# Who writes the fp32 queries of the second attention: ScalarE behind its rounded ones, or VectorE

## The chip, the cores and the metric

The kernel runs on all eight cores of one Trainium2 chip. Each core takes one of the eight batch rows and computes it alone; nothing passes between cores. The metric is the device time in microseconds of the slowest core.

Each core has TensorE (matrix products and transposes into PSUM, eight banks of 128 partitions by 512 fp32), VectorE, ScalarE and GpSimd (work on elements), and SyncE, whose queue issues most DMAs. Every engine runs its own list of instructions in order and waits on semaphores where it needs another's result. In the profile they are PE (with PEld for its weight loads), DVE, ACT, POOL and SP.

## What is computed

One row is x of 512 tokens by 256, with a context of 64 tokens by 256. Four blocks follow each other, each on a layer-normalised x and added to x:

```python
x = x + _L0_xattn_ref(_layernorm(x), ctx_1024, ...)   # 16 heads of 16, relative position bias
x = x + _L0_ffn_ref(_layernorm(x), ...)               # 8 experts, the best one by a router
x = x + _L1_xattn_ref(_layernorm(x), ctx_1024, ...)   # the block in which the change lies
x = x + _L1_ffn_ref(_layernorm(x), ...)               # ternary weights, square of relu, low-rank side path
```

The second attention, cut to what matters:

```python
Q = query @ Wq + bq
K = key @ Wk + bk
V = value @ Wv + bv
scores = jnp.einsum('bhqd,bhkd->bhqk', Q, K) / jnp.sqrt(jnp.float32(HEAD_DIM))
attn = jax.nn.softmax(scores, axis=-1)
ctx = jnp.einsum('bhqk,bhkd->bhqd', attn, V)
return ctx @ Wo + bo
```

In the last block the two weight matrices are first made ternary: divided by a mean of absolute values per row, rounded, and held between -1 and 1.

## The kernel before

**Stages and chunks.** The 512 tokens are worked in two chunks of 256 (CH = 2, W = 256). Chunk 0 is the second half of the tokens, chunk 1 the first. Features lie on the partitions in two blocks of 128 (KT = 2), so that a query tile is 128 x 2 x 256.

**What sets the order.** The table PROGRAMS has one list of pieces for each engine, written out by hand, each as name/chunk; run() calls them in that order. For the names, l is the attention (0 or 1): x2 the transposed normalised x, q1 the queries, m1 the rounded scores for the row maxima, t1 the maxima transposed, s1 the scores, w1 the sums of the exponentials, v1 the weighted values, d1 the sums transposed and inverted, r1 the inverses turned back, o1 the output projection with the residual. Of the last block, g1, f1 and a1 find power-of-two scales, tf, tg, tw and tx make the ternary weights, sr their output scales, and on GpSimd ub spreads the parts of the side path's matrix (ubig, ascaled, a3h, a3l), n2b adds the output bias to x. HOMES names the PSUM bank or banks of each piece; q1/0 lies in bank pj, q1/1 in r1. A bank's `ready` semaphore counts TensorE's fillings of it, its `freed` semaphore the readers that are through.

**Two forms of the queries.** The queries are wanted twice. qb, rounded to bf16, serves a first pass of products (m1) of which only the row maxima are used. q32, in fp32, serves the scores themselves (s1). In both attentions ScalarE writes qb out of PSUM (rounded_q) and raises qb_ready; VectorE waits for qb_ready, writes q32 (queries), and raises the bank's `freed`, on which TensorE's scores wait. In the second attention the bias bq is added in the same step, one instruction for each block of 128 features, so two for a chunk: L593 on ScalarE and L893 on VectorE.

**Around them on VectorE.** Behind the chunk 0 maxima come va1 (values, L790 and L792), q1/0, then f1/0: a run of small instructions (L816 to L1042) whose last one writes un and releases GpSimd's piece ub. Then q1/1, the maxima of chunk 1 (L904), the reciprocals d1/0 (L915), the weight pieces tf/0 and tw/0 (each L1033 from fp32 to fp16 and L1034 in place), att in r1/0 (L923), srow in sr/0 (L1047) and the residual o1/0.

**Around them on ScalarE.** x2/0, q1/0, x2/1, yg/0 (four roundings of weights, L709), t1/0, q1/1, s1/0 (four exponentials, L609), w1/0, d1/0.

**Around them on GpSimd.** ub/0 (L514 to L525), n2b/1 (L493), both in one chain behind un; next it is wanted for n3a/0 (rstd, L476).

**Around them on TensorE.** x2/0 va1/0 q1/0 g1/0 m1/0 x2/1 f1/0 q1/1 t1/0 s1/0 m1/1 w1/0 d1/0 v1/0 t1/1 r1/0 s1/1 sr/0 o1/0 w1/1. The output projection o1/0 waits for att of VectorE, and uses banks pj and tp; sr/0 uses tp just ahead of it.

Of the kernel before, what the change touches and what calls it, by code (L numbers as in the profile page):

```python
# [22 lines left out]
ALU = mybir.AluOpType  # L23
ACT = mybir.ActivationFunctionType
# [11 lines left out]
KT = D // P  # L36
# [57 lines left out]
for _name, _width in dict(rw=KT * E, rb=E, gate=1, bq=KT, bk=KT).items():  # L94
# [43 lines left out]
    "dve": """  # L138
        k0/0 n0a/0 n0a/1 sa/0 n0b/0 n0b/1 ka0/0 m0/0 q0/0 a0/0 q0/1 va0/0 m0/1 g0/0 f0/0 d0/0 we0/0 r0/0 we1/0 o0/0
        n1a/0 d0/1 n1b/0 we2/0 r0/1 x1/0 ka1/0 o0/1 n1a/1 n1b/1 g/0 x1/1 st/0 a1/0 g/1 we3/0 b/0 e2/0 e3/0 n2a/0 b/1  # L140
        e2/1 n2b/0 e3/1 n2a/1 g1/0 n2b/1 m1/0 va1/0 q1/0 f1/0 q1/1 m1/1 d1/0 tf/0 tw/0 r1/0 sr/0 o1/0 n3a/0 d1/1 tg/0
        n3b/0 r1/1 x3/0 o1/1 n3a/1 l/0 n3b/1 tx/0 x3/1 c0/0 l/1 c1/0 c2/0 c3/0 c0/1 c1/1 c2/1 c3/1 ya/0 yb/0 ya/1 yb/1
    """,
    "pe": """
# [43 lines left out]
def cols(c):  # L188
    return slice(first_tile(c) * P, first_tile(c) * P + W)
# [59 lines left out]
def xattn_ffn(nc, x, ctxT, wq0, wk0, wkq1, wvo, rel, ew, eb3r, bvo, wfc, wp, u, vfb, con, out):  # L249
    es = ExitStack()  # L250
    with es:
# [140 lines left out]
        def place(name, c, i=0):  # L392

            b_ = homes(name, c)[i]
            return Place(bank[b_], ready[b_], freed[b_], turn(name, c, i))
# [168 lines left out]
        def _(act):  # L564
# [19 lines left out]
            def rounded_q(l):  # L584
                def piece(c):
                    act.wait_ge(place(f"q{l}", c).ready, place(f"q{l}", c).turn)
                    src = place(f"q{l}", c).psum[:].rearrange("p (k t) -> p k t", k=KT)
                    if l == 0:
                        act.activation(qb[l][:, :, cols(c)], src, ACT.Copy).then_inc(qb_ready[l], 1)
                    else:  # L590
                        act.wait_ge(ld_con, 16)
                        for m in range(KT):
                            ins = act.activation(qb[l][:, m, cols(c)], src[:, m], ACT.Identity, bias=bq_s[:, m:m + 1])  # L593
                        ins.then_inc(qb_ready[l], 1)
                return piece

            def maxima(l):
# [145 lines left out]
        def _(dve):  # L743
# [21 lines left out]
            def keys(l):  # L765
                def piece(c):
                    dve.wait_ge(place(f"ka{l}", c).ready, place(f"ka{l}", c).turn)
                    src = place(f"ka{l}", c).psum[:, 0:KT * S].rearrange("p (k s) -> p k s", k=KT)
                    if l == 0:
                        ins = dve.tensor_copy(kraw[l][:], src)  # L770
                    else:
                        dve.wait_ge(ld_con, 16)
                        ins = dve.tensor_tensor(kraw[l][:], src, bc(bk_s, 2, S), ALU.add)
                    ins.then_inc(place(f"ka{l}", c).freed, 1)
                    dve.wait_ge(ld_con, 16)
                    dve.wait_ge(place(f"ka{l}", c).freed, place(f"ka{l}", c).turn)
                    for half in range(2):
                        ins = dve.tensor_scalar(kd[l][:, :, half], kraw[l][:], c_s["smask"][:, half:half + 1], None, ALU.mult)  # L778
                        if half == 0:
                            ins.then_inc(kraw_ready[l], 1)  # L780
                    ins.then_inc(kd_ready[l], 1)
                return piece

            def values(l):
                def piece(c):
                    dve.wait_ge(place(f"va{l}", c).ready, place(f"va{l}", c).turn)
                    src = place(f"va{l}", c).psum[:, 0:D]
                    if l == 1:
                        dve.wait_ge(ld_b, 16)
                        link(dve.tensor_tensor(vbias[:], src, bvb, ALU.add))  # L790
                        src = vbias[:]
                    dve.tensor_tensor(vb[l][:], src.rearrange("p (a b) -> p a b", a=NP), bc(c_s["vmask"], 1, NP),  # L792
                                      ALU.mult).then_inc(vb_ready[l], 1)
                    if l == 0:
                        dve.wait_ge(vb_ready[l], 1)
                    dve.engine_nop().then_inc(place(f"va{l}", c).freed, 1)
                return piece
# [87 lines left out]
            def queries(l):  # L885
                def piece(c):
                    dve.wait_ge(qb_ready[l], c + 1)
                    src = place(f"q{l}", c).psum[:].rearrange("p (k t) -> p k t", k=KT)
                    if l == 0:
                        ins = dve.tensor_copy(q32[l][:, :, cols(c)], src)  # L890
                    else:
                        for m in range(KT):
                            ins = dve.tensor_scalar(q32[l][:, m, cols(c)], src[:, m], bq_s[:, m:m + 1], None, ALU.add)  # L893
                    ins.then_inc(place(f"q{l}", c).freed, 1)
                return piece

            def maxima(l):
# [172 lines left out]
            def result(ii):  # L1070
# [10 lines left out]
            run("dve", dict(  # L1081
                k0=tables, **scales(G_MOE, moe_maxima, moe_after),
                **scales(G_FFN, lambda: None, ffn_after),
                ka0=keys(0), ka1=keys(1), va0=values(0), va1=values(1), q0=queries(0), q1=queries(1), m0=maxima(0), m1=maxima(1),
                d0=inverses(0), d1=inverses(1), r0=attention(0), r1=attention(1), o0=residual(0), o1=residual(1),
                **{f"n{n}a": statistics(n) for n in range(4)}, **{f"n{n}b": normalised(n) for n in range(4)},
                x1=low_x(1), x3=low_x(3), g=route, b=chosen_bias, **{f"we{ep}": low_experts(ep) for ep in range(4)},
# [423 lines left out]
```

## Time and profile before

| | |
|---|---|
| median of 3 runs | 123.34 us (122.96 to 124.15) |
| the profiled execution | 123.45 us |
| its span on the slowest core, core 3 | 121.7 us |
| spans of the other seven cores | 117.4 to 120.9 us |
| busy on core 3: TensorE | 104.9 us (86%) |
| VectorE | 83.7 us (69%) |
| ScalarE | 67.5 us (55%) |
| GpSimd | 46.0 us (38%) |

The span runs from the first to the last instruction of a core; the rest of the execution's time lies around it. All later times count from the start of core 3's span. A busy share is an average over stages of quite different kinds, and a TensorE matrix product counts as busy until its modelled end, so the table does not say which engine a stage waits for. That is read from the chain of waits and from the rows in order of time. In such a row stand start and duration, the engine, the source line, what is written from what, and in brackets how long the engine was idle before it and who released it.

### The profile page before, as it was taken

The page shows a single profiled execution, that of the slowest core. Times are in us where ns is not written, and L with a number is a line of the kernel's source. Part 1 is how long each engine was busy: PE and PEld are TensorE (multiplying, and loading weights), DVE is VectorE, ACT ScalarE, POOL GpSimd, SP SyncE. Part 2 cuts the span into 40 slices and gives each one's busy share as a digit, 9 for nine tenths or more (in the row PEclk, how much of TensorE's full clock was granted, in tenths as well). Part 3 has the DMA queues.
Part 4 walks back from the last instruction along what each step waited for, and adds up shares of the span by engine and source line. Part 5 has one row for each costly group of instructions (what it writes and reads, how often), then busy time and mean ns, then how long its engine had stood idle before and what let it go on. Part 6 is the DMA issues. An engine that isn't in the chain of part 4 may idle for free.

```text
span 121.7 us, 2195 instructions; the slowest of 8 cores (117.4 to 121.7 us)
## 1 busy us (share of the span) xinstructions
PE 104.9 (86%) x751; PEld 64.1 (53%) x751; DVE 83.7 (69%) x226; ACT 67.5 (55%) x141; POOL 46.0 (38%) x70
## 2 busy tenths in 40 slices
PE   5949987889996979999999987876888896999980
PEld 2324774443674656443444344642464475888870
DVE  1065803748448697796997797999686878458972
ACT  4007058853485599989862212755661427899600
POOL 8304060691000208019579602008900103778340
PEclk9995589999999999999999999999999999999999
DMA  2999966689980000000000000000443080300004
GB/s 50 213 356 309 291 213 120 65 190 304 323 345 32 5 0 3 0 0 0 0 5 0 0 0 3 3 0 5 86 92 80 15 76 0 86 5 0 0 23 150
DMA packets 9238, 10.49 MB, mean 86 GB/s; under 512 B 5720, under 2 KB 7820, under 8 KB 8844
## 3 DMA queue, kind: packets, MB, share of 16 engines
q1 hardware_dynamic: 9012, 10.07, 31.1%
q10 hardware_dynamic: 216, 0.28, 0.9%
q8 instruction: 6, 0.10, 0.3%
q14 instruction: 4, 0.03, 0.1%
HBM read 8.50 MB, written 0.55 MB: 74 GB/s over the span
## 4 chain that ended last, share of the span: by engine, by line
PE 62%; DVE 14%; ACT 10%; issue 6%; DMA 5%; DVEq 0%
PE ps_r L1109 12%; PE ps_tp L1109 6%; PE ps_pj L1109 6%; DMA con_s<-con 5%; PE ps_nd L1109 3%; ACT tfn L700 3%; PE ps_r L1285 3%; PE ps_at L1109 2%; PE ps_r L1421 2%; PE ps_r L1420 2%; ACT prob L609 2%; PE ps_r L1250 2%; DVE att L923 2%; DVE tfn L1034 2%; DVE x L982 1%
## 5 line engine op out<-in xcount | busy, mean ns | idle before, releaser
L476 POOL TENSOR_TENSOR rstd<-ve,neghalf 128x2 f32<-128x2 f32 x8 | 5.6, 696 | 36.5 <-DVE ve L867 36.5
L554 POOL TENSOR_TENSOR ew_s<-prob 128x512 f32<-128x512 f32 x7 | 8.8, 1261 | 3.4 <-ACT prob L723 3.3
L1066 DVE TENSOR_TENSOR ewl<-ew_s,ewh 128x512 f16<-128x512 f32 x8 | 7.8, 999 | 1.9 <-POOL ew_s L554 1.9
L1103 PE MATMUL ps_r<-idle 128*128 128x512 bf16 x19 | 7.7, 562 | 1.3 <-DVE idle L746 1.3
L486 POOL TENSOR_TENSOR kb<-kraw,con_s 128x512 bf16<-128x512 f32 x4 | 4.1, 1042 | 8.0 <-DVE kd L778 8.0
L874 DVE TENSOR_SCALAR xn<-x,mv,rstd 128x256 f32<-128x256 f32 x16 | 5.7, 401 | 1.3 <-POOL rstd L476 1.3
L1250 PE MATMUL ps_at<-q,kd 32*128 32x256 f32 x16 | 4.9, 397 | 1.0 <-issue 0.9
L1250 PE MATMUL ps_r<-q,kd 32*128 32x256 f32 x28 | 5.0, 400 | 0.7 <-ACT mT L600 0.7
L664 ACT ACTIVATE ewh<-ew_s,sc 128x1024 f16<-128x1024 f32 x4 | 4.6, 1143 | 1.7 <-DVE sc L827 1.7
L848 DVE SCALAR_TENSOR_TENSOR ewl<-ew_s,sc,ewh 128x1024 f16<-128x1024 f32 x4 | 5.1, 1280 | 0.4 <-ACT ewh L664 0.4
L1109 PE MATMUL ps_r<-ewh,xh 128*128 128x512 f16 x14 | 5.3, 380 | 0.0
L1109 PE MATMUL ps_r<-ewl,xh 128*128 128x512 f16 x14 | 5.3, 379 | 0.0
L1109 PE MATMUL ps_r<-ewh,xl 128*128 128x512 f16 x14 | 5.3, 379 | 0.0
L904 DVE TENSOR_REDUCE mx<-ps_r 128x8 bf16<-128x512 f32 x8 | 5.2, 682 | 0.1
L503 POOL TENSOR_TENSOR x<-x,num 128x512 f32<-128x512 f32 x2 | 2.5, 1272 | 7.3 <-ACT att L683 7.3
L1103 PEld LDWEIGHTS ps_r<-idle 128*128 128x128 bf16 x19 | 2.3, 131 | 5.5 <-issue 4.0
L729 ACT ACTIVATE ewh<-prob 128x512 f16<-128x512 f32 x8 | 5.1, 632 | 0.3
L1421 PE MATMUL ps_r<-xl,tfc 128*128 128x256 f16 x20 | 4.9, 272 | 0.0
L1420 PE MATMUL ps_r<-xh,tfc 128*128 128x256 f16 x20 | 4.9, 272 | 0.0
L624 ACT ACTIVATE den<-ps_r 128x256 f32<-128x256 f32 x3 | 1.2, 385 | 6.5 <-PE ps_r L1285 6.5
L904 DVE TENSOR_REDUCE mx<-ps_at 128x8 bf16<-128x512 f32 x2 | 1.4, 685 | 4.9 <-PE ps_at L1109 4.9
L639 ACT ACTIVATE klines<-ps_r 4x448 bf16<-4x448 f32 x1 | 1.2, 1158 | 6.4 <-PE ps_r L1153 6.4
(383 smaller groups left out, 349.6 us busy)
## 6 DMA issues: line engine op xcount, KB each, us to landing
ew_s<-ew SPq DMA_DIRECT2D x1, 2048.0 KB, 12.4
wvo_s<-wvo SPq DMA_DIRECT2D x2, 512.0 KB, 14.1
wfc_s<-wfc SPq DMA_DIRECT2D x1, 1024.0 KB, 10.9
wp_s<-wp SPq DMA_DIRECT2D x1, 1024.0 KB, 14.3
bst<-token_lines SPq DMA_DIRECT2D x2, 320.0 KB, 6.8
x<-x SPq DMA_DIRECT2D x2, 256.0 KB, 6.2
wkq_s<-wkq SPq DMA_DIRECT2D x1, 512.0 KB, 8.8
out<-x SPq DMA_DIRECT2D x4, 128.0 KB, 1.7
```

The costliest lines, as they stand in the source:

```text
L476: pool.tensor_tensor(rstd[n][:, tiles(c)], ve[n][:, tiles(c)], neghalf[:, tiles(c)], ALU.pow).then_inc(ln_rstd[n], 1)
L554: pool.tensor_tensor(sq[:, ms, cols(c)], relu[:, ms, cols(c)], relu[:, ms, cols(c)], ALU.mult).then_inc(sq_ready[j][c], 1)
L729: act.activation(rh[:, ms, cols(c)], relu[:, ms, cols(c)], ACT.Square).then_inc(rh_ready[j][c], 1)
L848: dve.scalar_tensor_tensor(ewl[:, :, EP[ep]], ew_s[:, :, EP[ep]], sc[:, G_MOE, C_EW:C_EW + 1], ewh[:, :, EP[ep]], ALU.mult, ALU.subtract). ...
L874: dve.tensor_scalar(xn[n][:, i], xs[n][:, i], mv[n][:, i, 0:1], rstd[n][:, i:i + 1], ALU.subtract, ALU.mult).then_inc(xn_ready[n], 1)
L904: dve.tensor_reduce(mx[l][:, first_tile(c) + i].rearrange("p (j r) -> p j r", j=PJ)[:, :, 2 * m:2 * m + 2], at.psum[:].rearrange("p (j h s ...
L1066: dve.tensor_tensor(rl[:, ms, cols(c)], sq[:, ms, cols(c)], rh[:, ms, cols(c)], ALU.subtract).then_inc(rl_ready[j][c], 1)
L1103: pe.matmul(place(name, c).psum[:], idle[:, 0:P], idle[:, P:], start=True, stop=True)
L1109: last = pe.matmul(dst, lhsT, rhs, start=n == 0, stop=n == len(terms) - 1)
L1250: pe.matmul(dst[j], kd[l][ROW[j], m].rearrange("p c s -> p (c s)"), q32[l][ROW[j], m, cols(c)], start=True, stop=False)
L1420: pe.matmul(dst, tfc[:, m * KT + k], xh[3][:, k, cols(c)], start=k == 0, stop=False)
L1421: pe.matmul(dst, tfc[:, m * KT + k], xl[3][:, k, cols(c)], start=False, stop=False)
```

## The change

In the second attention VectorE no longer has the pieces q1/0 and q1/1. ScalarE's rounded_q, behind its two instructions for qb and its signal qb_ready, reads the same PSUM bank again with two more instructions, writes q32 in fp32 with the same bias, and raises the bank's `freed`. The first attention stays as it was. Nothing else is moved.

```diff
@@ PROGRAMS["dve"]
-        e2/1 n2b/0 e3/1 n2a/1 g1/0 n2b/1 m1/0 va1/0 q1/0 f1/0 q1/1 m1/1 d1/0 tf/0 tw/0 r1/0 sr/0 o1/0 n3a/0 d1/1 tg/0
+        e2/1 n2b/0 e3/1 n2a/1 g1/0 n2b/1 m1/0 va1/0 f1/0 m1/1 d1/0 tf/0 tw/0 r1/0 sr/0 o1/0 n3a/0 d1/1 tg/0
@@ ScalarE, rounded_q
                         for m in range(KT):
                             ins = act.activation(qb[l][:, m, cols(c)], src[:, m], ACT.Identity, bias=bq_s[:, m:m + 1])
                         ins.then_inc(qb_ready[l], 1)
+                        for m in range(KT):
+                            ins = act.activation(q32[l][:, m, cols(c)], src[:, m], ACT.Identity, bias=bq_s[:, m:m + 1])
+                        ins.then_inc(place(f"q{l}", c).freed, 1)
@@ VectorE, queries
                     dve.wait_ge(qb_ready[l], c + 1)
                     src = place(f"q{l}", c).psum[:].rearrange("p (k t) -> p k t", k=KT)
-                    if l == 0:
-                        ins = dve.tensor_copy(q32[l][:, :, cols(c)], src)
-                    else:
-                        for m in range(KT):
-                            ins = dve.tensor_scalar(q32[l][:, m, cols(c)], src[:, m], bq_s[:, m:m + 1], None, ALU.add)
-                    ins.then_inc(place(f"q{l}", c).freed, 1)
+                    dve.tensor_copy(q32[l][:, :, cols(c)], src).then_inc(place(f"q{l}", c).freed, 1)
@@ run("dve", ...)
-                ka0=keys(0), ka1=keys(1), va0=values(0), va1=values(1), q0=queries(0), q1=queries(1), m0=maxima(0), m1=maxima(1),
+                ka0=keys(0), ka1=keys(1), va0=values(0), va1=values(1), q0=queries(0), m0=maxima(0), m1=maxima(1),
```

Line numbers differ by a few between the two programs: of ScalarE's lines behind rounded_q those of the changed kernel are 3 higher, of VectorE's behind queries 2 lower. The buffer q32 is called q in these rows.

VectorE in the second attention, from the values of va1/0 to the first instructions of f1/0, before:

```order
L792 TENSOR_TENSOR vb<-vbias,con_s 128x256
L796 ISA
L893 TENSOR_SCALAR q<-ps_pj,con_s 128x256 x2
L816 TENSOR_SCALAR amr<-ps_r 128x4
L820 SCALAR_TENSOR_TENSOR small<-amr,small 128x1
```

and in the changed kernel:

```order
L795 TENSOR_TENSOR vb<-vbias,con_s 128x256
L799 ISA
L819 TENSOR_SCALAR amr<-ps_r 128x4
L823 SCALAR_TENSOR_TENSOR small<-amr,small 128x1
L825 TENSOR_SCALAR amr<-amr 128x4
```

The scale instructions of f1/0 now follow the values directly.

VectorE from the last instructions of f1/0 (un is what GpSimd waits for) into the maxima of chunk 1, before:

```order
L1040 TENSOR_TENSOR small<-con_s,inv 128x1
L1042 SCALAR_TENSOR_TENSOR un<-u_s,small,sfcr 128x128
L893 TENSOR_SCALAR q<-ps_r,con_s 128x256 x2
L904 TENSOR_REDUCE mx<-ps_r 128x4x2 x2
L904 TENSOR_REDUCE mx<-ps_tp 128x4x2
```

and in the changed kernel:

```order
L1038 TENSOR_TENSOR small<-con_s,inv 128x1
L1040 SCALAR_TENSOR_TENSOR un<-u_s,small,sfcr 128x128
L902 TENSOR_REDUCE mx<-ps_r 128x4x2 x2
L902 TENSOR_REDUCE mx<-ps_tp 128x4x2
L902 TENSOR_REDUCE mx<-ps_r 128x4x2
L913 RECIPROCAL rd<-ps_r 128x2x8 x2
```

The maxima stand directly behind un.

ScalarE from the transposed x of chunk 0 to the first exponentials, before:

```order
L579 ACTIVATE xT<-ps_pj 128x2x256
L593 ACTIVATE qb<-ps_pj,con_s 128x256 x2
L579 ACTIVATE xT<-ps_r 128x2x256
L709 ACTIVATE wfc_s<-wfc_s,magic,sfcr 128x256 x4
L600 ACTIVATE mT<-ps_at 128x256
L593 ACTIVATE qb<-ps_r,con_s 128x256 x2
L609 ACTIVATE prob<-ps_r 128x2x256
```

and in the changed kernel:

```order
L579 ACTIVATE xT<-ps_pj 128x2x256
L593 ACTIVATE qb<-ps_pj,con_s 128x256 x2
L596 ACTIVATE q<-ps_pj,con_s 128x256 x2
L579 ACTIVATE xT<-ps_r 128x2x256
L712 ACTIVATE wfc_s<-wfc_s,magic,sfcr 128x256 x4
L603 ACTIVATE mT<-ps_at 128x256
L593 ACTIVATE qb<-ps_r,con_s 128x256 x2
L596 ACTIVATE q<-ps_r,con_s 128x256 x2
L612 ACTIVATE prob<-ps_r 128x2x256
```

Two instructions more stand ahead of the transposed x of chunk 1, and two more ahead of the first exponential of chunk 0. The lists of TensorE, GpSimd and SyncE are the same.

## Rows read from the trace of the kernel before

**Rows 1.** Spans of the cores and their mean granted TensorE clock, the slowest.

```profile
core 3: 121.7 us, clock 0.972
```

**Rows 2.** The chain that ended last, second attention: start, us, what.

```profile
79.75 0.39 ACT mT L600
...
80.44 0.45 PE ps_r L1250
...
89.57 0.70 DVE att L923
...
90.52 1.10 PE ps_pj L1109 x4
```

**Rows 3.** VectorE in order of time.

```profile
79.08 0.87 DVE L893 TENSOR_SCALAR q<-ps_pj,con_s 128x256 f32<-128x256 f32 x2
79.86 0.15 DVE L816 TENSOR_SCALAR amr<-ps_r 128x4 f32<-128x4 f32 x1
...
81.65 0.35 DVE L1042 SCALAR_TENSOR_TENSOR un<-u_s,small,sfcr 128x128 f32<-128x128 f32 x1
81.92 0.87 DVE L893 TENSOR_SCALAR q<-ps_r,con_s 128x256 f32<-128x256 f32 x2
...
86.05 0.37 DVE L915 RECIPROCAL rd<-ps_r 128x16 f32<-128x16 f32 x2 [0.87 <-PE ps_r L1302]
86.34 0.64 DVE L1033 TENSOR_SCALAR tfn<-wfc_s 128x1024 f16<-128x1024 f32 x1
87.09 1.51 DVE L1034 TENSOR_SCALAR tfn<-tfn 128x1024 f16<-128x1024 f16 x1
...
90.17 0.53 DVE L1047 TENSOR_SCALAR srow<-ps_tp,inv 128x256 f32<-128x256 f32 x1
...
95.55 0.43 DVE L1034 TENSOR_SCALAR tfn<-tfn 128x1024 f16<-128x1024 f16 x1
```

**Rows 4.** GpSimd in order of time; the last row is a3l's durations, shortest/median/longest in ns.

```profile
82.07 0.29 POOL L514 CAST ubig<-un 128x128 bf16<-128x128 f32 x1 [7.28 <-DVE un L1042]
...
86.39 0.69 POOL L525 TENSOR_TENSOR a3l<-ascaled,a3h 128x32 f16<-128x32 f32 x1
87.05 1.27 POOL L493 TENSOR_TENSOR x<-x,bvo_s 128x512 f32<-128x512 f32 x1
...
L525 POOL TENSOR_TENSOR a3l<-ascaled,a3h x5: 243/244/694, 85.6 to 86.4; 128x32 f16<-128x32 f32 x5
```

**Rows 5.** TensorE in order of time.

```profile
76.78 0.38 PE L1168 MATMUL ps_r<-diag,ones 4*128 4x4 f32 x2
...
86.95 0.29 PE L1227 MATMUL ps_r<-identb,mx 128*128 128x128 bf16 x2
...
89.31 0.71 PE L1394 MATMUL ps_tp<-dg,ones 128*128 128x128 f32 x4
...
91.45 1.03 PE L1109 MATMUL ps_tp<-wvo_s,att 128*128 128x256 f32 x4
```

**Rows 6.** ScalarE in order of time; the last row is L593's durations in ns.

```profile
74.45 0.84 ACT L593 ACTIVATE qb<-ps_pj,con_s 128x256 bf16<-128x256 f32 x2 [2.35 <-PE ps_pj L1109]
76.89 0.60 ACT L579 ACTIVATE xT<-ps_r 128x512 f32<-128x512 f32 x1 [1.60 <-PE ps_r L1180]
77.39 2.07 ACT L709 ACTIVATE wfc_s<-wfc_s,magic,sfcr 128x256 f32<-128x256 f32 x4
...
80.03 0.84 ACT L593 ACTIVATE qb<-ps_r,con_s 128x256 bf16<-128x256 f32 x2
81.80 0.60 ACT L609 ACTIVATE prob<-ps_r 128x512 f32<-128x512 f32 x1 [0.93 <-PE ps_r L1256]
82.29 0.59 ACT L609 ACTIVATE prob<-ps_tp 128x512 f32<-128x512 f32 x1
...
89.86 1.57 ACT L609 ACTIVATE prob<-ps_r 128x512 f32<-128x512 f32 x3
...
L593 ACT ACTIVATE qb<-ps_r,con_s x2: 470/474/479, 80.0 to 80.4; 128x256 bf16<-128x256 f32 x2
```

## The prediction

> **What bounds the kernel now.** I read the spans first [rows 1]: core 3 is the slowest at 121.7 us; the execution took 123.45, so 1.75 lies around the span, and it stands 0.11 above the median of 123.34. The eight cores run the same sequence between the same neighbours, so I reason on core 3.
>
> Then the chain that ended last, through the second attention [rows 2, 3]. The reader is to see that it does not pass through either of VectorE's fp32 query writes. It goes: ScalarE's transposed maxima (79.75), TensorE's chunk 0 scores (80.44), ScalarE's four exponentials (from 81.80), TensorE's sums, ScalarE's copy, two transposes, VectorE's reciprocals (86.05). From there it stays on VectorE although nobody needs that: four instructions of the feed-forward weights (tf and tw, L1033 and L1034) stand ahead of the product that the attention wants, att (89.57). One of them took 1.51 us. Then TensorE's output projection o1/0 (90.52), and behind it the sums of chunk 1.
>
> VectorE's own rows say how far its query writes are from that chain [rows 3]. Before the reciprocals it sat idle for 0.87 us, waiting for TensorE. So time saved on VectorE ahead of 86.05 only makes this idle longer; nothing on VectorE up to there can move the end directly. What it can do is move whoever is released by VectorE: GpSimd, which sat 7.3 us until VectorE had written un (L1042) [rows 4].
>
> **What is removed.** Chunk 0: 2 instructions, 0.87 us as a pair, L893 at 79.08; the next instruction of VectorE, amr (L816), began at 79.86. Its operand came from a TensorE product of 76.78 to 77.16 [rows 5], so it starts at 79.08 instead: 0.78 us earlier, and un with it, ending at 81.22 instead of 82.00. Chunk 1: the pair at 81.92, 0.87 us again; the row maxima behind it no longer wait for it, but only for their products. It won't help much: the third and fourth products wait for banks that ScalarE's exponentials free, so the maxima end about half a us earlier. Their reader, the transpose t1/1, comes behind v1/0 on TensorE at 86.95 [rows 5] and doesn't see it. Both terms are zero on the path; the 0.87 us idle ahead of the reciprocals becomes about 1.3.
>
> **What is added.** Four ScalarE instructions, 128x256 out of PSUM with a bias. The nearest row is their own twin, the rounding pair L593: 474 ns each, 0.84 for the pair [rows 6], so one more instruction costs 0.84-0.47 = 0.37. The upper bound is L709, the same shape and function from SBUF: four in 2.07, so 0.52 apiece. I take 0.37, since the source and the bias are those of L593 and only the output's type differs; L709, which writes fp32, is the bound for that.
>
> Chunk 0: the pair runs from 75.29, the end of L593, to about 76.1, in the 1.60 us that ScalarE sat idle until 76.89 for the transposed x of chunk 1. Cost zero, cover left 0.8. Rounded first, so TensorE's row-maximum products don't see it. Chunk 1: rounding ends at 80.87, then 0.74 more: 81.61, by the upper bound 81.91. The first exponential started at 81.80 after 0.93 us idle. And an exponential starts about 0.11 before the one ahead ends (0.60 long, begun 0.49 apart, at 81.80 and 82.29), so even by the upper bound it is on time. The cover left is 0.19 by the value I take. Would that cover go, the exponentials, the sums, the reciprocals and the scores of chunk 1 would all come later by the excess.
>
> **What waits move.** The scores now wait for ScalarE's release of the query bank rather than VectorE's. For chunk 0 that was 79.95, now 76.1. But they also wait for the transposed maxima, which ended at 80.14 [rows 2], and TensorE started at 80.44. The later wait stays, so no gain. For chunk 1: release at 81.6 for 82.8, while the scores stand behind t1/1 (86.95) on TensorE. No gain.
>
> **What GpSimd's shift does.** This is the only term that reaches the path. GpSimd's pieces after un (ub) and its bias addition for chunk 1 (L493) are a fixed train: un ends at 82.00, L493 starts at 87.05. Move it 0.78 and it would start at 86.27. In the train the last of the five a3l instructions took 694 ns where the shortest took 243 [rows 4]: it ran from 86.39 to 87.08, just while VectorE's L1033 ran (86.34 to 86.98). And VectorE's L1034, started at 87.09 beside L493 (87.05 to 88.32), took 1509 ns where its twin without GpSimd beside it (95.55) took 427. So either holds the other off until it is done, whichever was first. Earlier by 0.78, the last a3l starts at 85.61 and meets nothing, saving its 0.45 too; the a3l instructions start 0.2 apart, so L493 starts at 85.82 and ends at 85.82+1.27 = 87.09. L1033 comes at 86.34, inside it. It is now the one held off, to 87.09. How much is left to do after that: L1034 ended 0.28 after L493's end, 0.15 less than its 0.43; L1033 by the same allowance needs 0.64-0.15 = 0.49, so it ends at 87.58. L1034 follows 0.11 later and, GpSimd being done, takes 0.43: 88.12 instead of 88.60. The gain is 0.48; if L1033's start-up isn't hidden behind the wait (0.64 in full), 0.33. I take 0.45.
>
> The Trainium skill has this case: SBUF — State Buffer, section "Who interferes with whom", says that VectorE in a two-port mode (a tensor_scalar from SBUF to SBUF can be one) and GpSimd share one port pair, held for a whole instruction by whoever comes first. The trace agrees with a 694 ns a3l and a 1509 ns L1034. By a milder reading, in which fp32 L1033 is not held off by L493, the sum would be that of the second rival below.
>
> **What takes the gain, and what caps it.** att starts at 89.12 for 89.57. TensorE [rows 2, 5] has the scores of chunk 1 and the two L1394 products of sr until 90.02, which don't move; o1/0 started 90.52, 0.27 after att ended. Now att ends at 89.81, plus 0.27: 90.08, just behind 90.02. So the path can give at most 0.50. o1/0's second half needs the bank that VectorE's srow (L1047) frees: srow can't start before sr ends at 90.02, and frees it at about 90.6, while the second half wants it at 91.01. The sums of chunk 1 stand behind o1/0; the exponentials they need end at 91.43 [rows 6], and o1/0, two halves of 0.93, now ends at 91.94 for 92.38, so they follow it down. After that everything hangs on this: the second pair of weight instructions (95.55), the normalised x behind it, and the weights whose turning DMA waits for that instruction, move together [rows 3]. Sum: 123.45-0.45 = 123.00 for the profiled execution, 122.9 against the median.
>
> **Rivals.** (1) No change, 123.3: GpSimd's train doesn't come early enough to finish a3l before L1033, or what is gained is waited away in the feed-forward part. For it: L1033 now pays a stall of the same kind, 0.75 us of the old 1.08. Against it: with 0.78 of shift, a3l ends 0.5 us ahead of L1033. (2) L1033 is not held off by L493; or GpSimd finishes before 86.34. Then VectorE loses nothing and gains 1.08, but TensorE isn't free before 90.02: 0.50, so 122.8. For it: in the rows L1033 is only ever seen as the one that came first. (3) Slower: ScalarE's chunk 1 pair runs over the exponentials. The excess is 2s-1.04 for s us an instruction (0.93 idle and 0.11 overlap); it moves the reciprocals, where the stall behind L493 swallows it, but also scores 1 and sr on TensorE, so the gain of 0.5 is eaten first: slower from s = 0.77, and at s = 1.0, 123.8. Against it: that is twice the 0.37, and half as much again as the 0.52. (4) The edit doesn't do what it says: nothing speaks for it, both writes are plainly in ScalarE's list.
>
> **How the numbers follow.** Forecast 0.64; rival 1 0.18; rival 2 0.10; rival 3 0.04; 0.04 for something unseen in either direction. About 1% (1.2 us) is what a measurement of this kernel can tell from no change, and the gain is capped at 0.50 us, or 0.4%. So within 1% is 0.93, faster 0.03, slower 0.04. The bounds of the mechanisms are 122.8 and 123.4; the three runs of before spread from 0.38 below their median to 0.81 above it, and that spread, not the mechanisms, sets most of the range: 122.4 to 123.9.
>
> **What would show it.** In the profile after: VectorE's amr directly behind vb; four L596 rows on ScalarE, 0.37 apart, none delaying an exponential (idle before the first about 0.2 instead of 0.93); all five a3l at about 0.24; L493 starting 0.5 us before the fp32 tf instruction, which takes about 1.25 us, and the fp16 one back at 0.43; o1/0 0.45 earlier relative to the reciprocals. Wrong if L1034 still takes 1.5, if the exponentials start late, or if o1/0 starts earlier and the end doesn't move.

## The result, and the profile after: 0.43 us less, and a comparison that says more

The changed kernel took 122.41 us as the median of 14 runs (120.36 to 123.3), the kernel before 122.89 as the median of its 14 beside it (121.9 to 124.62). The medians lie 0.48 us apart, a ratio of 0.996; the means, 122.27 and 123.02, lie 0.75 apart, give or take 0.31. The comparison's own ratio is 0.9881, with a 95% interval of 0.9832 to 0.9929. So the kernel became faster, by 1.2% as that comparison has it, where I had given "faster by over 1%" a chance of 0.03.

That ratio is formed over fast executions alone, and an execution counts as slow when it lies over 1.5% above the fastest of its own kernel, or when one half of the chip lags behind the other at a lower clock. The changed kernel's fastest took 120.36 us, so that only four of its 14 are kept, the four shortest: 120.36, 121.06, 121.43 and 121.99, with a median of 121.25. The fastest of the kernel before took 121.9, and 11 of its 14 lie within 1.5% of that, with a median of 122.59. These two medians alone give 0.989. So the 1.2% sets the four best of one kernel against most of the other's; over all executions it is 0.4% by the medians and 0.6% by the means.

The median of 122.41 is 0.5 below the predicted 122.9 and only 0.01 inside the range of 122.4 to 123.9. Nearly all of the 0.5 is the starting point: the three executions that I started from had a median of 123.34, all 14 have 122.89.

The profiled execution took 121.99 us; its slowest core is now core 1, with 120.2 us of span at a mean granted clock of 0.972, the same clock as that of the slowest core before [rows 1]. On it TensorE is busy for 104.7 us, VectorE for 82.4, ScalarE for 68.9, GpSimd for 45.6.

**The change is where it was expected, and so is its gain.** VectorE of the changed kernel in order of time, slowest core (start, duration, engine, line, operation, written from read, count, and in brackets the idle time before it and who ended it):

```profile
78.06 0.16 DVE L819 TENSOR_SCALAR amr<-ps_r 128x4 f32<-128x4 f32 x1
...
79.86 0.35 DVE L1040 SCALAR_TENSOR_TENSOR un<-u_s,small,sfcr 128x128 f32<-128x128 f32 x1
...
81.22 1.29 DVE L902 TENSOR_REDUCE mx<-ps_r 128x8 bf16<-128x512 f32 x2 [1.01 <-PE ps_r L1107]
...
85.03 0.37 DVE L913 RECIPROCAL rd<-ps_r 128x16 f32<-128x16 f32 x2 [1.32 <-PE ps_r L1300]
85.32 1.30 DVE L1031 TENSOR_SCALAR tfn<-wfc_s 128x1024 f16<-128x1024 f32 x1
86.73 0.43 DVE L1032 TENSOR_SCALAR tfn<-tfn 128x1024 f16<-128x1024 f16 x1
88.13 0.68 DVE L921 TENSOR_TENSOR att<-ps_pj,num 128x512 f32<-128x512 f32 x1
89.04 0.54 DVE L1045 TENSOR_SCALAR srow<-ps_tp,inv 128x256 f32<-128x256 f32 x1 [0.22 <-PE ps_tp L1392]
...
117.64 0.43 DVE L1076 TENSOR_TENSOR x<-x 128x256 f32<-128x256 f32 x1
```

Read it beside [rows 3]. The 1.51 us of the fp16 instruction have become 0.43; the fp32 one ahead of it has gone from 0.64 to 1.30. Together they take 1.73 for 2.15. And the idle time ahead of the reciprocals has grown from 0.87 to 1.32: that is where VectorE's saved query writes went. The two profiled executions are shifted by more than this (their slowest cores lost different amounts ahead of the change), so starts are compared from an event that both have, the reciprocals. From there att comes at 3.10 for 3.52, and the output projection o1/0 at 4.04 (89.07 - 85.03) for 4.47 (90.52 - 86.05).

GpSimd of the changed kernel, and its short a3l instructions (shortest, median and longest in ns):

```profile
80.27 0.29 POOL L514 CAST ubig<-un 128x128 bf16<-128x128 f32 x1 [6.50 <-DVE un L1040]
...
84.79 1.28 POOL L493 TENSOR_TENSOR x<-x,bvo_s 128x512 f32<-128x512 f32 x1
...
L525 POOL TENSOR_TENSOR a3l<-ascaled,a3h x5: 243/244/246, 83.8 to 84.6; 128x32 f16<-128x32 f32 x5
```

No a3l is held off any more: 246 ns at most where [rows 4] had 694. L493 starts at 84.79, 0.53 us ahead of the fp32 instruction at 85.32. That one waits for it: L493 ends at 86.07, and the fp32 instruction at 86.62, 0.55 later.

ScalarE of the changed kernel:

```profile
73.44 0.84 ACT L593 ACTIVATE qb<-ps_pj,con_s 128x256 bf16<-128x256 f32 x2 [2.35 <-PE ps_pj L1107]
74.17 0.84 ACT L596 ACTIVATE q<-ps_pj,con_s 128x256 f32<-128x256 f32 x2
75.88 0.60 ACT L579 ACTIVATE xT<-ps_r 128x512 f32<-128x512 f32 x1 [0.87 <-PE ps_r L1178]
...
79.01 0.83 ACT L593 ACTIVATE qb<-ps_r,con_s 128x256 bf16<-128x256 f32 x2
79.73 0.85 ACT L596 ACTIVATE q<-ps_r,con_s 128x256 f32<-128x256 f32 x2
80.78 0.60 ACT L612 ACTIVATE prob<-ps_r 128x512 f32<-128x512 f32 x1 [0.20 <-PE ps_r L1254]
...
L596 ACT ACTIVATE q<-ps_r,con_s x2: 486/490/493, 79.7 to 80.1; 128x256 f32<-128x256 f32 x2
```

The pair for chunk 0 fits into the wait for the transposed x of chunk 1, of which 0.87 us is left. In chunk 1 the fp32 write takes 490 ns an instruction where the rounding write took 474 [rows 6], and ScalarE still idles for 0.20 us before the first exponential, which TensorE's scores release.

The chain that ended last, slowest core of the changed kernel:

```profile
79.43 0.45 PE ps_r L1248
...
80.78 2.07 ACT prob L612 x4
...
84.99 1.00 PE ps_tp L1270 x16
86.00 0.22 PE ps_r L1225 x2
86.21 0.62 PE ps_pj L1311 x4
86.99 0.45 PE ps_at L1248
88.36 0.64 PE ps_tp L1392 x4
89.00 0.07 issue
89.07 1.10 PE ps_pj L1107 x4
```

In [rows 2] it ran through VectorE's att. Now it is drawn over TensorE alone, from v1/0 through t1/1, r1/0 and s1/1 to sr (L1392) and o1/0. That rests on sr's modelled end, 89.00. att ended at 88.81, 0.26 before o1/0; before it was 90.27, 0.25 ahead. So att is still what releases o1/0, with TensorE close behind it; e5_n2b_before below measures how close.

**One number for the change.** I take the time from ScalarE's first exponential of chunk 0 to the start of VectorE's last instruction, and call it the stretch. On the two slowest cores the granted clock was 1.00 all through it. On core 3 of before it is 119.09 - 81.80 = 37.29 us, on core 1 of after 117.64 - 80.78 = 36.86. The last row before:

```profile
119.09 0.43 DVE L1078 TENSOR_TENSOR x<-x 128x256 f32<-128x256 f32 x1
```

All eight cores of before lie between 37.25 and 37.30, all eight of after between 36.81 and 36.87, whatever each had lost ahead of it. Nothing that the change does ahead of the exponentials escapes this number: from ScalarE's first L593 of the second attention, just ahead of the first new instruction, to the first exponential all cores of both kernels take 7.33 to 7.39 us. The stretch is a reading good to a few hundredths of a microsecond, where whole executions scatter by two microseconds. I use it below for every kernel. The change is worth 0.43 us, or 0.35% of the time. The comparison says 1.2%.

**Where the two spans differ beyond that.** 121.7 - 120.2 is 1.5 us; 0.43 of it is in the stretch, so some 1.0 lies ahead of it: the first exponential starts at 80.78 for 81.80. TensorE of the changed kernel, core 1, early in the program, and its window of 9 to 16 us (length, busy us with counts of TensorE, its weight loads, VectorE, ScalarE and GpSimd, then granted clock, DMA share and GB/s):

```profile
7.62 0.73 PE L1141 MATMUL ps_r<-ohb,relp 32*8 32x224 bf16 x6 [1.12 <-DVE relp L766]
```

```profile
9.00:16.00 7.00, 6.94 (x27) 4.99 (x26) 3.62 (x17) 2.35 (x4) 2.86 (x4) 0.52 0.95 301
```

And the same product and window in the kernel before, core 3, whose rows the prediction did not look at:

```profile
8.40 0.73 PE L1143 MATMUL ps_r<-ohb,relp 32*8 32x224 bf16 x6 [1.67 <-DVE relp L763]
```

```profile
9.00:16.00 7.00, 7.00 (x29) 4.71 (x27) 4.33 (x21) 2.15 (x2) 2.02 (x3) 0.52 0.96 294
```

Both slowest cores are granted half the clock over the same 7 us (0.52 of full speed; 0.50 is the 1.2 GHz level). But TensorE's product on a small table, relp, which waits for the table to be loaded and split, came at 8.40 before and at 7.62 after. 0.78 of the 1.0 us is there by then, 65 us ahead of the change. The lists of instructions up to there are the same in both kernels.

The experiments ask two things: is the 0.43 made as I said, and what is the rest?

### The profile page after: what moved, and what is told of

Read it like the earlier page. It is cut to its first block, busy times and chain, and to the rows that moved or that the text cites. A ratio compares the mean times of both kernels' runs of the same rounds, so it can differ in the third digit from the quotient of the medians.

```text
span 120.2 us, 2195 instructions; the slowest of 8 cores (117.0 to 120.2 us)
## 1 busy us (share of the span) xinstructions
PE 104.7 (87%) x751; PEld 64.2 (53%) x751; DVE 82.4 (69%) x222; ACT 68.9 (57%) x145; POOL 45.6 (38%) x70
## 4 chain that ended last, share of the span: by engine, by line
PE 67%; DVE 11%; ACT 10%; issue 5%; DMA 5%; DVEq 0%
PE ps_r L1107 12%; PE ps_tp L1107 6%; PE ps_pj L1107 6%; DMA con_s<-con 5%; PE ps_nd L1107 3%; ACT tfn L703 3%; PE ps_r L1283 3%; PE ps_at L1107 2%; PE ps_r L1248 2%; PE ps_r L1419 2%; PE ps_r L1418 2%; ACT prob L612 2%; PE ps_at L1248 2%; PE ps_r L1178 2%; DVE x L980 1%
```

## Experiments

Each run stands beside runs of the kernel before on the same chip. There the kernel before took a median of 124.04 us with e1_again to e4_delay, 122.96 with e5_n2b_before to e9_warm, 122.53 with w1_before_warm to w3_all_warm, and 122.76 with the last two. These four medians of one and the same kernel lie up to 1.5 us apart, so nothing is compared across them. The ratio in the table is again formed over the kept executions only, the median over all.

| run | median, us (n) | ratio to before (95%) | stretch, us |
|---|---|---|---|
| the kernel before | 122.53 to 124.04 | 1 | 37.25 to 37.30 |
| e1_again | 123.06 (7) | 0.9893 (0.981 to 0.9976) | 36.81 to 36.88 |
| e2_chunk0 | 123.7 (6) | 0.9832 (0.9717 to 0.9947) | 36.80 to 36.88 |
| e3_chunk1 | 123.54 (6) | 0.9876 (0.977 to 0.9982) | 37.24 to 37.30 |
| e4_delay | 123.77 (12) | 0.9951 (0.9889 to 1.0012) | 37.25 to 37.27, one core 37.13 |
| e5_n2b_before | 122.52 (4) | none given | 36.63 to 36.66 |
| e6_n2b_after | 122.2 (4) | none given | 36.64 to 36.65 |
| e7_all | 122.02 (4) | none given | 36.43 to 36.44 |
| e9_warm | 120.4 (4) | none given | 36.85 to 36.87 |
| w1_before_warm | 121.47 (12) | 0.995 (0.9906 to 0.9994) | 37.29 to 37.32 |
| w2_after_warm | 120.77 (6) | 0.9877 (0.983 to 0.9924) | 36.86 to 36.89, two cores 36.72 |
| w3_all_warm | 120.75 (6) | 0.9851 (0.9794 to 0.9907) | 36.43 to 36.44 |
| w4_before_warm2 | 120.83 (12) | 0.9922 (0.9877 to 0.9968) | 37.26 to 37.31, one core 37.13 |
| w5_after_warm2 | 120.64 (6) | 0.9892 (0.982 to 0.9964) | 36.86 to 36.89 |

### The changed kernel again: e1_again

No edit.

> The changed kernel once more, unaltered, in new rounds beside the kernel before. Theory A (the gain is only what the order of GpSimd and VectorE gives behind the first exponential of the second attention): the stretch from the first exponential of s1/0 to the start of VectorE's last instruction is 36.8 to 36.9 us on every core (37.25 to 37.30 before), the stretch ahead of it is the same as before wherever the granted clock is the same, and the ratio of times comes out near 0.996. Theory B (a real gain of over 1% is there, part of it elsewhere): the ratio is again 0.985 to 0.991, and a stretch ahead of 80 us is shorter at the same granted clock.

The stretch is that of the first profile to a hundredth. 0.43 us alone would give a ratio of 0.9965 (1 - 0.43/124.04). The ratio measured, 0.9893, is again lower, though here the interval takes 0.9965 in.

### One chunk at a time: e2_chunk0 and e3_chunk1

In e2_chunk0 ScalarE writes the fp32 queries of chunk 0 only, VectorE those of chunk 1:

```diff
-  va1/0 f1/0 m1/1
+  va1/0 f1/0 q1/1 m1/1
@@ ScalarE, rounded_q, behind qb_ready
+                        if c != 0:
+                            return
```

> Only chunk 0's fp32 queries go to ScalarE; VectorE keeps its pair for chunk 1, behind f1/0. Theory A: un still comes 0.78 us early, so GpSimd's train does, and the whole gain stays: exponential to end 36.8 to 36.9 us, the fp32 weight instruction 1.3 us and the fp16 one 0.43. Rival (the gain comes from VectorE's lighter load as such): half of it is lost, 37.05 us.

e3_chunk1 is the other half: VectorE keeps q1/0 ahead of f1/0.

```diff
-  va1/0 f1/0 m1/1
+  va1/0 q1/0 f1/0 m1/1
@@ ScalarE, rounded_q, behind qb_ready
+                        if c != 1:
+                            return
```

> Only chunk 1's fp32 queries go to ScalarE; VectorE keeps its pair for chunk 0, ahead of f1/0. Theory A: un and GpSimd's train stay where they were before, so nothing is gained: exponential to end 37.25 to 37.30 us, the fp16 weight instruction 1.5 us again, a3l's last 0.69. Rival (lighter load as such): 37.05 us.

In time, GpSimd's bias addition (L493) and VectorE's two weight instructions in e2_chunk0, core 3:

```profile
82.71 1.28 POOL L493 TENSOR_TENSOR x<-x,bvo_s 128x512 f32<-128x512 f32 x1
83.24 1.30 DVE L1038 TENSOR_SCALAR tfn<-wfc_s 128x1024 f16<-128x1024 f32 x1
84.65 0.43 DVE L1039 TENSOR_SCALAR tfn<-tfn 128x1024 f16<-128x1024 f16 x1
```

and in e3_chunk1, core 3, with its a3l:

```profile
84.78 0.64 DVE L1038 TENSOR_SCALAR tfn<-wfc_s 128x1024 f16<-128x1024 f32 x1
85.49 1.26 POOL L493 TENSOR_TENSOR x<-x,bvo_s 128x512 f32<-128x512 f32 x1
85.53 1.51 DVE L1039 TENSOR_SCALAR tfn<-tfn 128x1024 f16<-128x1024 f16 x1
...
L525 POOL TENSOR_TENSOR a3l<-ascaled,a3h x5: 244/244/694, 84.0 to 84.8; 128x32 f16<-128x32 f32 x5
```

Chunk 0's edit alone has the whole gain of the stretch; chunk 1's alone has none of it, and its rows are those of the kernel before, the 694 ns and the 1.51 us included. So the write ahead of un carries it all.

Now the column of ratios: e3_chunk1, with nothing gained in the stretch, is given as 0.9876, and e2_chunk0 as 0.9832. The first rests on three of six executions (121.76, 121.86 and 123.09), the second on two of six (121.5 and 121.88); the medians of all six stand to that of the kernel before as 0.996 and 0.997. A comparison that gives 1.2% to a kernel without the gain can't be read as the size of the gain. This is the first sign that the 1.2% of the result is mostly something else.

### Giving GpSimd's time back: e4_delay

The changed kernel, with two additions of 128 x 256 on VectorE ahead of f1/0, written to a spare tile that nothing reads.

```diff
@@ VectorE, values, at the end of the piece
+                    if l == 1:
+                        for m in range(2):
+                            dve.tensor_tensor(spare[:, m], vbias[:], bvb, ALU.add)
```

> The changed kernel with two spare additions on VectorE (128x256, fp32, from SBUF, into a tile that nobody reads) between va1/0 and f1/0, about 0.8 us together, in the place of the removed pair. Theory A: un comes as late as before, and with it the collision: exponential to end 37.25 to 37.30 us, fp16 weight instruction 1.5 us. Rival (the gain comes from ScalarE holding and releasing the query bank, or from fewer PSUM reads on VectorE): it stays at 36.8 to 36.9.

VectorE's two weight instructions in e4_delay, core 3:

```profile
84.15 0.63 DVE L1035 TENSOR_SCALAR tfn<-wfc_s 128x1024 f16<-128x1024 f32 x1
84.89 1.50 DVE L1036 TENSOR_SCALAR tfn<-tfn 128x1024 f16<-128x1024 f16 x1
```

ScalarE still writes all fp32 queries, and yet the stretch is 37.25 again and the fp16 instruction takes 1.50 us. So it is not who writes the queries that counts, but when un is done.

### Taking the collision away otherwise: e5_n2b_before and e6_n2b_after

The opposite test. The bias addition L493 (n2b/1) needs nothing of un; it stood behind ub/0 only by the order of GpSimd's list. Both kernels move it ahead of the long wait for un; e5_n2b_before in the kernel before, e6_n2b_after in the changed one.

```diff
-  n2a/0 n2b/0 n2a/1 ub/0 n2b/1 n3a/0
+  n2a/0 n2b/0 n2b/1 n2a/1 ub/0 n3a/0
```

> The kernel before, with one thing moved: GpSimd adds the output bias for chunk 1 (n2b/1, 1.27 us) ahead of n2a/1 and ub, some 14 us earlier, so that it isn't beside VectorE's ternary instructions any more. VectorE still writes the fp32 queries. Theory A (collision is all that the change removed, and TensorE's sr caps it at 0.50 us): both tfn instructions at 0.64 and 0.43, exponential to end 36.75 to 36.80 us on every core, as good as the changed kernel or 0.05 better. Rival (the gain needs the queries on ScalarE): 37.25 to 37.30.

> The changed kernel with the same move of n2b/1. Theory A: no collision at all, VectorE's att 0.6 us earlier than in the changed kernel, but TensorE is not free before sr is done, so exponential to end 36.75 to 36.80 us: 0.05 better than the changed kernel, no more, and equal to the run of the kernel before with this move. Rival (the stall left in the changed kernel, 0.65 us, is still on the path): 36.2 us.

GpSimd's bias addition and VectorE in e5_n2b_before, core 1:

```profile
69.47 1.26 POOL L493 TENSOR_TENSOR x<-x,bvo_s 128x512 f32<-128x512 f32 x1 [3.54 <-DVEq L1001]
...
83.02 0.63 DVE L1033 TENSOR_SCALAR tfn<-wfc_s 128x1024 f16<-128x1024 f32 x1
83.76 0.43 DVE L1034 TENSOR_SCALAR tfn<-tfn 128x1024 f16<-128x1024 f16 x1
...
85.16 0.68 DVE L923 TENSOR_TENSOR att<-ps_pj,num 128x512 f32<-128x512 f32 x1
...
86.74 0.54 DVE L1047 TENSOR_SCALAR srow<-ps_tp,inv 128x256 f32<-128x256 f32 x1 [0.89 <-PE ps_tp L1394]
```

and TensorE:

```profile
85.99 0.71 PE L1394 MATMUL ps_tp<-dg,ones 128*128 128x128 f32 x4
86.54 1.03 PE L1109 MATMUL ps_pj<-wvo_s,att 128*128 128x256 f32 x4
```

Both weight instructions run unhindered, 0.63 and 0.43. The two kernels end up alike, at 36.64, whoever writes the queries: without the collision the change is worth nothing (0.01 us). I had expected 36.75 to 36.80 for e5_n2b_before, from the cap of the prediction; that was 0.12 too high. That e6_n2b_after would go to 36.2, as the rival had it, was wrong too. The gain is 0.64 to 0.65 over the kernel before, where the full price of the collision, 1.08 us, is gone. The cap is TensorE: att is ready at 85.84, the products of sr start at 85.99, and o1/0 enters at 86.54. It starts 0.55 after sr does, though sr is drawn with a duration of 0.71: the next product enters before the modelled end of the last.

That is the size I had wrong in the prediction. Its "the path can give at most 0.50" came from taking sr's end (90.02) as the earliest start of o1/0; it can be 0.15 earlier than that.

### TensorE's list, then: e7_all

e6_n2b_after, with att between the two kinds of weight pieces, and sr behind w1/1 in bank r1, so that TensorE does o1/0 first.

```diff
@@ VectorE
-  d1/0 tf/0 tw/0 r1/0 sr/0 o1/0 n3a/0
-  n3b/0 r1/1 x3/0
+  d1/0 tf/0 r1/0 tw/0 o1/0 n3a/0
+  n3b/0 r1/1 sr/0 x3/0
@@ TensorE
-  s1/1 sr/0 o1/0 w1/1 d1/1
+  s1/1 o1/0 w1/1 sr/0 d1/1
@@ HOMES
-  "sr": "tp"
+  "sr": "r1"
```

> The changed kernel with n2b/1 moved as in the run before, the product sr taken out from ahead of o1/0 on TensorE (now behind w1/1, in bank r1, read by VectorE ahead of x3/0), and VectorE's att taken between tf/0 and tw/0. Theory A: the cap goes; o1/0 starts as soon as the scores of chunk 1 are issued, and the sums of chunk 1 then wait for their exponentials: exponential to end about 36.4 us, 0.45 below the changed kernel. Rival (something else behind o1/0 holds the end): 36.8 us.

VectorE in e7_all, core 1:

```profile
85.07 0.69 DVE L921 TENSOR_TENSOR att<-ps_pj,num 128x512 f32<-128x512 f32 x1 [0.74 <-ACT num L620]
```

and its TensorE:

```profile
86.13 1.13 PE L1107 MATMUL ps_pj<-wvo_s,att 128*128 128x256 f32 x4
...
88.40 1.07 PE L1283 MATMUL ps_r<-prob,con_s 128*32 128x256 f32 x16 [0.27 <-ACT prob L612]
```

The stretch is 36.43, 0.86 below before and 0.21 below e6_n2b_after. How much of the 0.21 is due to att's place and how much to sr's was not run apart. Two waits are new. att waits 0.74 us for ScalarE's copy of the values (L620), but that does not show in the time: att ends at 85.76, and o1/0 enters at 86.13, 0.21 behind TensorE's last score product (85.92), as sr did in e5_n2b_before (85.99 behind 85.78). The sums of chunk 1 wait 0.27 for its exponentials, and that is on the path, which now runs over ScalarE.

### What the other microseconds are: e9_warm

The table of the 8 cores says where to look. In the profiled execution of before, core 2 over the same 9 to 16 us:

```profile
9.00:16.00 7.00, 5.88 (x34) 3.76 (x34) 3.60 (x17) 3.58 (x6) 2.73 (x3) 1.00 0.98 310
```

Core 2 is granted the full clock, 1.00 (2.4 GHz), and gets 34 products done where core 3, at 0.52, gets 29. TensorE of core 3 had been idle for 1.67 us ahead of the fall. Core 2 made the same product at 6.81, without such a gap. Cores 0, 1 and 4 fall later, between 21 and 28 us, each around a gap of 1.4 to 1.5 us. A gap does not decide it: core 1 had waited 1.44 us for relp and was still granted 1.00 from 9 to 16 us, and core 7, after 0.50 us, fell between 10 and 14. Core 2 ended the execution after 118.4 us of span, core 3 after 121.7. Two of the changed kernel's eight (span and mean granted clock) show the same again, 118.4 us where the clock held and 120.2 where it didn't:

```profile
core 1: 120.2 us, clock 0.972
core 2: 118.4 us, clock 1.000
```

Over 58 executions of the kernel before, taken beside the experiments, a core at clock 1.000 had a mean span of 118.53 us (176 spans), one at 0.984 to 0.9875 119.92 (92), one at 0.970 to 0.974 121.05 (53). So 1% of mean clock is worth about 0.9 us, twice the whole change. And the time is that of the slowest of eight cores, so one fallen core sets it. In e9_warm TensorE gets idle products into those gaps, in the changed kernel; they multiply a constant tile into the bank that the next piece then fills anew, and nobody reads them.

```diff
-WARM = {"bl/0": 14, "d1/0": 1, "ka0/0": 2, "m1/0": 1, "sa/0": 3, "x0/0": 2}
+WARM = {"bl/0": 18, "d1/0": 1, "ka0/0": 2, "m0/0": 3, "m1/0": 1, "s0/0": 5, "sa/0": 3, "x0/0": 2}
```

> The changed kernel with 12 more idle products on TensorE in the first 22 us (bl/0 18 for 14, m0/0 3, s0/0 5), to fill the gaps of 0.9 to 1.7 us after which the granted clock fell to one half on some cores. Theory A says that the difference between a ratio of 0.988 and the 0.4% of the traces is how many cores lost the clock early on: with the gaps filled fewer cores fall (mean clock over 0.995 for 0.987), and since the time is that of the slowest core the median drops by 1 to 2 us, while exponential to end stays 36.8 to 36.9. Rival (the fall doesn't depend on TensorE's gaps): as many cores at 0.97 to 0.986 as before, and the time up by the products added on the path, 0 to 0.8 us.

It took 120.4 us (120.2 to 121.03) beside 122.96 for the kernel before (120.62 to 124.51); no core fell below 0.99 in any of its four executions. The stretch is unchanged, 36.85 to 36.87. Of the 2.56 us between the medians the change has 0.43 by the stretch; that leaves some 2 us for twelve idle products, which the next runs measure in the kernel before as well.

### The change with the clock held: w1_before_warm to w5_after_warm2

The same table WARM in the kernel before (w1), the changed kernel (w2) and e7_all (w3); w4 and w5 are w1 and w2 once more on another chip.

> The kernel before with the 12 idle products that kept the clock in the last run (bl/0 18 for 14, m0/0 3, s0/0 5). Theory A: its early clock holds as well, mean clock over 0.995, and the time is 0.4 us above that of the changed kernel with the same products, about 120.8 us for 120.4; exponential to end 37.25 to 37.30 us. Theory B (the change itself is worth over 1%): 1.2 us or more between the two.

> The changed kernel with the same 12 idle products, on the same chip and in the same rounds as the kernel before with them. Theory A: 0.4 us, or 0.35%, below it. Theory B: over 1% below it.

> The 12 idle products together with the changed kernel, n2b/1 moved ahead, sr behind w1/1 and att between tf/0 and tw/0. Both theories: the parts lie in different stages and add up: exponential to end 36.4 us as without the idle products, mean clock over 0.995, about 120.0 us, 2.4% below the kernel before.

> The kernel before with the 12 idle products once more, for a second count against the changed kernel with them. Theory A (the change is worth 0.43 us): the two medians are 0.3 to 0.6 us apart, and the mean spans of cores at full clock 0.3 to 0.6. Theory B (over 1%): 1.2 us or more in both.

> The changed kernel with the 12 idle products once more, in the same rounds. Theory A: 0.3 to 0.6 us below its twin; theory B: 1.2 us or more below it.

TensorE in w2_after_warm, core 3, start of the program:

```profile
5.66 1.67 PE L1101 MATMUL ps_r<-idle 128*128 128x512 bf16 x7
7.27 0.73 PE L1141 MATMUL ps_r<-ohb,relp 32*8 32x224 bf16 x6
```

and its stretch of 9 to 16 us:

```profile
9.00:16.00 7.00, 6.63 (x39) 4.64 (x39) 3.17 (x16) 3.95 (x7) 2.73 (x3) 1.00 0.97 304
```

In the kernel before itself the idle products are worth 122.53 - 121.47 = 1.06 us on one chip and 122.76 - 120.83 = 1.93 on the other. They run right up to the one that waited for relp, and the clock stays at 1.00. Cores below 0.99 per execution went from 2.5 in the kernel before to 0.33, 0.17 and 0.33 in these three on one chip, and on the other from 2.9 to 0.08 and 1.0 in w4 and w5.

With the clock held, the two kernels stand 121.47 to 120.77 and, on the other chip, 120.83 to 120.64: 0.70 and 0.19 us, 0.45 in the mean. The spans of the cores at full clock alone say 118.73 to 118.16 (0.56, give or take 0.11) and 118.41 to 118.03 (0.38, give or take 0.09). All of these lie about the 0.43 of the stretch, and none near the 1.46 us that 1.2% would be. One of the six executions of w5_after_warm2 took 133.4 us, with a core at a mean clock of 0.834; the median hardly feels it, but the added products are no full protection.

w3_all_warm is the best of all: a ratio of 0.9851. Against w2_after_warm its stretch has 0.43 more gained, but the medians are 120.75 and 120.77; six executions each can't show it. In e7_all too the stretch alone shows its gain.

## Why the prediction was right, and where it was wrong

**Right, with the size: the mechanism.** Saved time ahead of the reciprocals became idle time (predicted 1.3, measured 1.32). What counted was un, 0.78 us earlier (it begins 2.15 us behind vb for 2.93), and through it GpSimd. The a3l instructions went clear (694 to 246 ns at most), L493 came 0.53 ahead of the fp32 weight instruction (predicted 0.5), that one took 1.30 (predicted 1.25), the fp16 one 0.43 (0.43). o1/0 came 0.43 earlier, where I had said 0.45. e2_chunk0, e3_chunk1 and e4_delay show that it goes by un alone, and e5_n2b_before with e6_n2b_after that it is the meeting of L493 with the weight instructions and nothing more. After L493's end the fp32 instruction needed 0.55 us; of my two allowances, 0.49 and 0.64, the first was nearer.

**Right: ScalarE has room.** 490 ns an instruction and 0.36 apart, where I took the 0.37 of its rounding twin and not the 0.52 of L709; an idle time of 0.20 before the first exponential, as predicted. Rival 3 fell with it.

**The rivals.** Rival 1, no change, is refuted by the stretch. So is rival 2, that a fp32 instruction isn't held off by L493: held off it was, from 0.64 to 1.30. The Trainium skill, SBUF — State Buffer, section "Who interferes with whom", has VectorE, in a two-port mode, share one pair of ports with GpSimd, held for a whole instruction by whoever comes first; the trace agrees in both orders: a 694 ns a3l where VectorE was first, and 1.51 us (before) or 1.30 us (after) for a weight instruction where GpSimd was.

**Mis-sized: the cap.** For "the path can give at most 0.50" it should have been 0.64 to 0.65, by e5_n2b_before and e6_n2b_after. It did not bind here. I had read it from the modelled end of sr. The distance from start to start, 0.55, was to be had.

**Failed: from 0.43 us to a verdict.** The step that failed is in "How the numbers follow": "1% (1.2 us) is what a measurement of this kernel can tell from no change, and the gain is capped at 0.50 us", hence 0.93 for "within 1%" and 0.03 for "faster". It put at nothing what lies outside the changed stage: it took for granted that this is spread alike in both kernels' executions, and judged that spread by three of them (122.96 to 124.15). The comparison then gave 1.2%, not 0.4%. Over 14 executions the kernel before went from 121.9 to 124.62 and the changed one from 120.36 to 123.3, seven of them below the range's 122.4. What the runs showed in its place:

- The gain is 0.43 us by the stretch in every profile of the changed kernel (two cores of w2_after_warm gave 0.57), and 0.19 to 0.70 by whole executions with the clock held.
- The 1.2% is made by which executions are kept, four of 14 on one side. A kernel without the gain, e3_chunk1, is given 0.9876 in the same way, over three of six.
- How long an execution takes hangs first on how many cores lose TensorE's clock at 9 to 28 us, at 0.9 us for each 1% of mean clock, and, in the two profiled executions, on when relp is there. Both lie far ahead of the first instruction that the change touches (some 73 us), and up to there both kernels have the same lists.
- Without the added idle products an execution in which all eight cores keep a clock of 0.99 or more is rare, and where it occurs it sets the bound for which others are kept. The changed kernel had one in its first 14, the 120.36. The kernel before had four in the 58 beside the experiments: 120.62, 120.71, 121.01 and 121.13. So it reaches that level too; its 14 in the comparison, the fastest at 121.9, held no time like it.

What is not shown is why the changed kernel had such an execution in that comparison and the kernel before had none. Cores below 0.99 per execution were 3.4 for the kernel before over its 58 executions; for the changed one they were 2.6 in the comparison and 4.7 in e1_again, where the kernel before had 5.2 beside it. The clocks of the kernel before in the comparison itself are not on record. These counts fit chance between sets of some 14 executions. They don't exclude that something early in the program depends on what stands later in it, and what a program before or a neighbour on the chip does wasn't tried.

The medians, 122.89 and 122.41, are 0.48 apart, about what the stretch says. So the gain was right by its mechanism; that the time lay inside the range, by 0.01 us, was luck; and the verdict to which I gave 0.93 did not come.

## What to carry to other kernels

- When an engine gets less to do and was idle anyway, follow whom it releases. Here the query writes left VectorE's path untouched, and paid because GpSimd's bias addition then came before a long instruction of VectorE's instead of between two. Better yet is to move the colliding instruction to where its engine idles: one name in GpSimd's list gave 0.64 us, more than the whole change.
- For edits of a few tenths of a microsecond compare the time from one event to another behind the edit, on all cores. It is good to hundredths here, where eight-core times scatter by two microseconds and their ratio by a per cent.
- Ask how many executions a ratio rests on, and by what bound they were kept. Where the bound hangs on the fastest one, a single lucky execution moves the ratio by most of a per cent.
- Look at the granted clock of each core first: what TensorE loses early in the program can be worth several such changes.

## What the runs showed of the hardware

- Clock 0.50 over 10 to 16 us on core 3 of before, behind 1.67 us of idle TensorE, while core 2 of the same execution, without that gap, kept 1.00. In the same execution cores 0, 1 and 4 fall between 21 and 28 us, around gaps of 1.4 to 1.5 us. Twelve more idle products took the median of the kernel before from 122.53 to 121.47 us and, on another chip, from 122.76 to 120.83. The fall is not tied to a gap one to one: core 7 of before fell to 0.50 at 11 to 13 us behind 0.50 us of idle TensorE, its core 1 kept 1.00 up to 16 us behind 1.44, and core 5 of the changed kernel's profile waited 2.15 us for relp and kept a mean clock of 1.000.
- A VectorE instruction that waits for GpSimd does not need its whole duration afterwards: the fp32 one 0.55 us of 0.64, the fp16 one 0.28 of 0.43.
- ScalarE's two 128 x 256 writes out of PSUM start 0.36 to 0.37 us apart though each is drawn with 0.47 to 0.49; TensorE's o1/0 entered 0.55 us after the start of products drawn with 0.71.
